# A fused Mamba, cross-attention and FFN layer in fp32 on one core: K and V of the context move into the last batch and the tail of the first pass, and the prologue's loads are reordered

### What is the reference?

```python
def mamba(x):                      # x: 8 x 512 x 512, DI = 1024, 16 states
    xc, res = split(x @ W_in.T)
    u = silu(conv_depthwise_4_taps(xc) + b_conv)
    dt, B, C = split(u @ W_xproj.T)            # 32, 16, 16 columns
    delta = softplus(dt @ W_dt.T + b_dt)
    h_t = exp(delta * A) * h_(t-1) + delta * B * u      # scan over 512 positions
    y = (sum_n h_t * C + u * D) * silu(res)
    return y @ W_out.T
def xattn(q, ctx):                 # ctx: 8 x 77 x 512, 16 heads of 32
    q, k, v = q @ Wq.T + bq, ctx @ Wk.T + bk, ctx @ Wv.T + bv
    return softmax(masked(q k^T / sqrt(32))) v @ Wo.T + bo
def ffn(x):
    xr, xk = mu_r * x + (1 - mu_r) * prev(x), mu_k * x + (1 - mu_k) * prev(x)
    return sigmoid(xr @ W_r.T) * (relu(xk @ W_k.T) ** 2 @ W_v.T)
x = layernorm(x + mamba(x))
x = layernorm(x + xattn(x, ctx))
x = layernorm(x + ffn(x))
```

### What was edited?

K and V of the context are computed in the first pass. `V_SLOTS` names eight steps of its last batch after which TensorE computes V of one batch into bank A, ScalarE copies it out and SyncE stores it to DRAM; K of the first six batches follows for one block of heads in step (5, 5), and for the others, with K of the last two batches, after the last step. There, the output projections of the last batch are also split: all terms but the last channel group come ahead of the last state sums. The weights and the context are loaded into tiles that are no longer needed. `w_q` and the first row of `x1` are loaded into the tile of `diag_b`, which both passes now share, as is `ident`. The second pass loads K and V back, adds the bias of V on GpSimd, and waits for its weights in five parts. In the prologue `w_x` is loaded right behind the third tile of `w_u` with a semaphore of its own, `x_product` comes one turn later, the tiles of `w_u` for the second batch are requested ahead of the rows of C, and the preloaded activation table has another name. At each change of batch, ScalarE's share of `diag_b` is made in other steps (index 4 in the last group of the batch before, indices 5, 6, 7 in steps 0, 1, 2 where they were in 1, 2, 4).

```diff
     SUMS = (6, 7)
     NSUM = len(SUMS)
     BANK_A, BANK_B = 6, 7
+    LAST = NB - 1
+    NK = ctx_t.shape[2] // NB
+    CTX_PARTS = ((0, 3 * NK), (3 * NK, 6 * NK), (6 * NK, NB * NK))
+    V_SLOTS = ((0, 5), (1, 1), (1, 5), (2, 1), (3, 1), (4, 1), (4, 5), (5, 1))
...
+        wv_s = kst = xt[NB % 2]
+        wk_s, ctx_u = u[NB % 2][:, 0:KT], u[NB % 2][:, KT:2 * KT]
+        vst = [w[:].rearrange("p k q -> p (k q)") for w in wu]
+
+        def ctx_part(i):
+            n0, n1 = CTX_PARTS[i]
+            return wx[:].rearrange("p d q -> p (d q)")[:, 0:KT * (n1 - n0)].rearrange("p (k n) -> p k n", k=KT)
+
+        def k_rest(j):
+            w = 2 * NK
+            return vst[j // 3][:, (j % 3) * w:(j % 3 + 1) * w]
...
+            def load_ctx(i):
+                if i == 0:
+                    sp.wait_ge(x_proj, NB)
+                else:
+                    sp.wait_ge(v_proj, 3 * i)
+                n0, n1 = CTX_PARTS[i]
+                sp.dma_start(ctx_part(i), ctx_t[:, :, n0:n1]).then_inc(ctx_loaded[i], 16)
+
+            def load_wv():
+                sp.wait_ge(r_proj, LAST * ND)
+                sp.dma_start(wv_s[:], wv).then_inc(wv_loaded, 16)
+                sp.wait_ge(tap_last, NG)
+                sp.dma_start(bcv[:, 0:KT], bk).then_inc(bk_loaded, 16)
+
+            def load_wk():
+                sp.wait_ge(o2_proj, LAST * TT)
+                sp.dma_start(wk_s, wk).then_inc(wk_loaded, 16)
+                sp.dma_start(ctx_u[:, :, 0:6 * NK], ctx_t[:, :, 0:6 * NK]).then_inc(wk_loaded, 16)
+
+            def store_v(i):
+                sp.wait_ge(v_taken, i + 1)
+                sp.dma_start(v_dram[i], vst[i % 2][0:NK, :]).then_inc(v_stored[i % 2], 16)
+
+            def store_k():
+                for j in range(KT):
+                    sp.wait_ge(k_taken, j + 1)
+                    sp.dma_start(k_dram[:, j, 0:6 * NK], kst[:, j, 0:6 * NK]).then_inc(k_stored, 16)
+                for j in range(KT):
+                    sp.wait_ge(k_taken, KT + j + 1)
+                    sp.dma_start(k_dram[:, j, 6 * NK:], k_rest(j)).then_inc(k_stored, 16)
+
+            def load_next():
+
+                sp.wait_ge(dbu_ready, TOTAL)
+                nq = KT * DM
+                sp.dma_start(shared[:, 0:nq], wq.rearrange("p k q -> p (k q)")).then_inc(next_loaded, 16)
+                sp.wait_ge(stored, 16 * TT)
+                for tb in range(TT):
+                    sp.dma_start(shared[:, nq + tb * DM:nq + (tb + 1) * DM], x1[0, tb * P:(tb + 1) * P, :]
...
             load_first_wu(1)
             for dst, src in first_loads:
                 sp.dma_start(dst[:], src).then_inc(w_loaded, 16)
-            for j in range(2, ND):
+            load_first_wu(2)
+            for dst, src in rest_loads[0:1]:
+                sp.dma_start(dst, src).then_inc(wx_loaded, 16)
+            for j in range(3, ND):
                 load_first_wu(j)
-            for dst, src in rest_loads:
+            for dst, src in rest_loads[1:]:
                 sp.dma_start(dst, src).then_inc(w_rest_loaded, 16)
             for g in range(2):
                 load_wres(g)
             load_xt(1)
             sp.dma_start(wout[:], w_out).then_inc(wout_loaded, 16)
+            for n in range(ND, ND + 2):
+                load_wu(n)
             store_c(0)
             for p in range(NC):
                 load_c(0, p)
-            for n in range(ND, ND + 2):
-                load_wu(n)
...
+                    if d == ND - 1 and b + 2 == NB:
+                        load_ctx(0)
+                        load_wv()
+                    if b == LAST and d < 6:
+                        if d == 3:
+                            load_wk()
+                        for i in range(NB):
+                            if V_SLOTS[i][0] == d:
+                                store_v(i)
+                            if i in (2, 5) and V_SLOTS[i][0] == d:
+                                load_ctx(i // 3 + 1)
...
+            load_next()
+            store_k()
             for tb in range(TT):
                 store(NB - 1, tb)
+            sp.wait_ge(next_loaded, 16 * (TT + 1))
+            for i in range(2):
+                sp.wait_ge(v_stored[i], 16 * (NB // 2))
+            sp.wait_ge(k_stored, 16 * 2 * KT)
...
-                            pe.wait_ge(z2_done, b * TT)
+                            pe.wait_ge(k_taken, 1)
...
+            def v_context(i):
+
+                if i == 0:
+                    pe.wait_ge(wv_loaded, 16)
+                    pe.wait_ge(z1_done, (LAST - 1) * TT + 3)
+                elif i == 4:
+                    pe.wait_ge(z2_done, (LAST - 1) * TT + 2)
+                elif i == 5:
+                    pe.wait_ge(z2_done, (LAST - 1) * TT + 4)
+                else:
+                    pe.wait_ge(v_taken, i)
+                pe.wait_ge(ctx_loaded[i // 3], 16)
+                for kt in range(KT):
+                    m = nc.tensor.matmul(ps[0:NK, BANK_A, :], ctx_part(i // 3)[:, kt, i % 3 * NK:(i % 3 + 1) * NK],
+                                         wv_s[:, kt, :], start=(kt == 0), stop=(kt == KT - 1))
+                m.then_inc(v_proj, 1)
+
+            def k_context(j, bank):
+
+                if j == 0:
+                    pe.wait_ge(v_taken, NB)
+                    pe.wait_ge(wk_loaded, 32)
+                for kt in range(KT):
+                    m = nc.tensor.matmul(ps[:, bank, 0:6 * NK], wk_s[:, kt, j * P:(j + 1) * P], ctx_u[:, kt, 0:6 * NK],
+                                         start=(kt == 0), stop=(kt == KT - 1))
+                m.then_inc(k_proj, 1)
+
+            def k_context_rest(j, bank, n0):
+                for kt in range(KT):
+                    m = nc.tensor.matmul(ps[:, bank, n0:n0 + 2 * NK], wk_s[:, kt, j * P:(j + 1) * P],
+                                         ctx_part(2)[:, kt, :], start=(kt == 0), stop=(kt == KT - 1))
+                m.then_inc(k_proj, 1)
...
+                if b == LAST and (d, k) in V_SLOTS:
+                    v_context(V_SLOTS.index((d, k)))
+                if b == LAST and (d, k) == (5, 5):
+                    k_context(0, BANK_A)
...
                 u_product(j, j % 4, range(KT))
-                if j >= 2:
-                    x_product(0, [j - 2])
-            for j in (ND - 2, ND - 1):
-                x_product(0, [j])
+                if j >= 3:
+                    x_product(0, [j - 3])
+            x_product(0, [ND - 3, ND - 2])
+            x_product(0, [ND - 1])
             pe.wait_ge(w_loaded, 16 * len(first_loads))
-            pe.wait_ge(w_rest_loaded, 16 * len(rest_loads))
+            pe.wait_ge(w_rest_loaded, 16 * (len(rest_loads) - 1))
...
+            pe.wait_ge(scanned, TOTAL)
+            for j in range(1, KT):
+                k_context(j, j - 1)
+            for j in range(3):
+                k_context_rest(j, 3, j * 2 * NK)
+            pe.wait_ge(z1_done, LAST * TT + 3)
+            k_context_rest(3, BANK_A, 0)
+            out_first(LAST, 3, [5])
+            for tb in range(TT):
+                pe.wait_ge(k_taken, (2, 3, 4, 7)[tb])
+                out_second(LAST, tb, tb, range(MOST[tb], ND - 1))
             for k in SUMS:
                 state_sum(NG - 1, k)
             y_transposes(NG - 1)
-            out_first(NB - 1, 3, [5])
             for tb in range(TT):
-                out_second(NB - 1, tb, tb, range(MOST[tb], ND))
+                out_second(LAST, tb, tb, [ND - 1])
...
+                if b == LAST and (d, k - 1) in V_SLOTS:
+                    take_v(V_SLOTS.index((d, k - 1)))
+                if b == LAST and (d, k) == (5, 6):
+                    act.wait_ge(bk_loaded, 16)
...
-                if feeds and d == 7 and k - 1 in (1, 2):
-                    act_diag(b + 1, k - 1)
-                if back and d == 0 and k in (0, 1, 2, 4):
-                    act_diag(b, (4, 5, 6, 6, 7)[k])
+                if feeds and d == 7 and k in (2, 3, 6):
+                    act_diag(b + 1, {2: 1, 3: 2, 6: 4}[k])
+                if back and d == 0 and k < 3:
+                    act_diag(b, k + 5)
+
+            def take_v(i):
+                act.wait_ge(v_proj, i + 1)
+                if i >= 2:
+                    act.wait_ge(v_stored[i % 2], 16 * (i // 2))
+                nc.scalar.copy(vst[i % 2][0:NK, :], ps[0:NK, BANK_A, :]).then_inc(v_taken, 1)
+
+            def take_k(j, bank):
+                act.wait_ge(k_proj, j + 1)
+                nc.scalar.activation(kst[:, j, 0:6 * NK], ps[:, bank, 0:6 * NK], ACT.Identity,
+                                     bias=bcv[:, j:j + 1]).then_inc(k_taken, 1)
+
+            def take_k_rest(j, bank, n0):
+                act.wait_ge(k_proj, KT + j + 1)
+                nc.scalar.activation(k_rest(j), ps[:, bank, n0:n0 + 2 * NK], ACT.Identity,
+                                     bias=bcv[:, j:j + 1]).then_inc(k_taken, 1)
...
-            nc.scalar.preload_act_table_set("softplus_and_others")
+            nc.scalar.preload_act_table_set("softplus")
...
+            for j in range(1, KT):
```

(157 more changed lines are left out.)

9 lines of the change are left out of this document (2 added, 7 removed).

### Where does the old version spend its time?

One profiled execution on the slowest core, in us unless ns is written; L12 is line 12 of the kernel. 1 busy time (PEld: TensorE's weight loads), 2 busy tenths in 40 slices (PEclk: granted clock), 3 DMA queues, 4 the chain that ended last, 5 costly groups with the idle time before them and its releaser, 6 DMA issues. The chain is left out here.

```text
span 2526.6 us, 38368 instructions
## 1 busy us (share of the span) xinstructions
PE 2335.9 (92%) x15232; PEld 1397.4 (55%) x15232; DVE 1841.3 (73%) x2168; ACT 1562.5 (62%) x2597; POOL 1669.1 (66%) x911
## 2 busy tenths in 40 slices
PE   7888999999899999999999988777999999999997
PEld 3565666666566656566656666543445544554543
DVE  4898898898898889889889888751465465366453
ACT  4687787877788778788778787731333433433332
POOL 0798899898899889889989989951332233143130
PEclk9899999999999999999999999888999999999998
DMA  5577978877878877787797787755000000000000
GB/s 189 124 166 152 225 157 178 217 167 160 217 158 183 202 176 161 171 217 160 164 223 165 164 201 155 159 114 209 1 3 32 34 20 15 34 34 1 17 17 17
DMA packets 100225, 325.73 MB, mean 129 GB/s; under 512 B 9424, under 2 KB 43728, under 8 KB 69328
## 3 DMA queue, kind: packets, MB, share of 16 engines
q0 software_dynamic: 27648, 201.34, 40.2%
q1 hardware_dynamic: 72400, 121.95, 14.2%
HBM read 104.89 MB, written 17.04 MB: 48 GB/s over the span
## 5 line engine op out<-in xcount | busy, mean ns | idle before, releaser
L865 POOL TENSOR_TENSOR mamba_ring<-mamba_ring,mamba_c_row 128x1024 f32<-128x1024 f32 x512 | 1277.5, 2646 | 54.8 <-DVE mamba_ring L753 54.4
L753 DVE TENSOR_TENSOR_SCAN mamba_ring<-mamba_ring,ps 128x512 f32<-128x512 f32 x1024 | 1173.9, 1200 | 138.0 <-PE ps L369 134.2
L583 ACT ACTIVATE mamba_ring<-mamba_delta,mamba_a_neg 128x512 f32<-128x512 f32 x1024 | 658.7, 710 | 69.9 <-DMA mamba_ring<-mamba_ring 68.6
L369 PE MATMUL ps<-mamba_diag_b,mamba_v_t 64*128 64x128 f32 x8192 | 589.0, 286 | 75.6 <-DVE mamba_ring L753 70.7
L369 PEld LDWEIGHTS ps<-mamba_diag_b,mamba_v_t 64*128 64x128 f32 x8192 | 505.3, 190 | 267.1 <-issue 139.0
L874 POOL DMA_DIRECT2D mamba_ring<-mamba_ring x192 | 181.5, 946 | 128.1 <-DMA mamba_ring<-mamba_ring 89.5
L1520 POOL TENSOR_TENSOR xf_pr<-xf_pr,xf_top 128x1232 f32<-128x1232 f32 x32 | 75.0, 2343 | 280.9 <-DVE xf_top L1438 280.9
L335 PE MATMUL ps<-mamba_xt,mamba_wres 128*128 128x512 f32 x512 | 242.9, 618 | 0.0
L278 PE MATMUL ps<-mamba_xt,mamba_wu 128*128 128x512 f32 x464 | 218.6, 615 | 9.8 <-DMA mamba_xt<-x_t 5.5
L727 DVE SCALAR_TENSOR_TENSOR mamba_u<-ps,mamba_wcv,mamba_u 128x511 f32<-128x511 f32 (+2 forms) x192 | 142.1, 740 | 84.8 <-ACT mamba_u L548 82.3
L1513 POOL TENSOR_TENSOR xf_xn<-xf_xn,xf_bo_s 128x512 f32<-128x512 f32 x32 | 39.5, 1267 | 204.1 <-PE xf_ps L1088 204.1
(11 more groups left out here) (117 smaller groups left out, 2921.8 us busy)
## 6 DMA issues: line engine op xcount, KB each, us to landing
mamba_ring<-mamba_ring POOLq DMA_DIRECT2D x192, 1024.0 KB, 7.7
mamba_c_row<-c_rows SPq DMA_DIRECT2D x32, 1024.0 KB, 11.7
mamba_wres<-w_res SPq DMA_DIRECT2D x64, 256.0 KB, 4.7
mamba_wu<-w_u SPq DMA_DIRECT2D x58, 256.0 KB, 3.9
mamba_xres<-x SPq DMA_DIRECT2D x32, 256.0 KB, 9.0
x<-mamba_xres SPq DMA_DIRECT2D x32, 256.0 KB, 4.4
xf_xn<-x SPq DMA_DIRECT2D x32, 256.0 KB, 3.9
out<-xf_xn SPq DMA_DIRECT2D x32, 256.0 KB, 2.4
```

Source lines behind the costliest of these rows:

```text
L369: m = nc.tensor.matmul(ps[:, 2 * s + i, tb * P:(tb + 1) * P], v_t[g % 2][i * H:(i + 1) * H, tb * P:(tb + 1) * P], diag_b[i * H:(i + 1) * H ...
L583: a = nc.scalar.activation(ring[:, q % NR, i, :], delta[:, d % EARLY, :], ACT.Exp, scale=a_neg[:, d, 2 * k + i:2 * k + i + 1])
L753: m = nc.vector.tensor_tensor_scan(ring[:, r, i, :], ring[:, r, i, :], both[:, bass.ds(i, T, 2)], 0.0, ALU.mult, ALU.add)
L865: nc.gpsimd.tensor_tensor(ring[:, q % NR], ring[:, q % NR], c_row[:, 2 * k:2 * k + 2, :], ALU.mult).then_inc(c_done, 1)
```

### What were the times without the change?

| | before |
|---|---|
| time, median of 3 runs (lowest to highest) | 2535.44 us (2531.02 to 2536.31) |
| the profiled execution's own time, and its span | 2528.41 us, 2526.6 us |
| TensorE matmul busy | 2335.9 us, 92% of the span |
| VectorE, ScalarE, GpSimd busy | 1841.3, 1562.5, 1669.1 us |
| TensorE and GpSimd busy in 670 to 880 us, in the midst of the first pass | 203.63 and 187.79 of 210 us |
| last L865 of the first pass starts, last store of x1 issued, first instruction of the second pass | 1674.90, 1703.68 to 1708.14, 1710.28 us |
| mean granted TensorE clock | 0.974 of 2.4 GHz |

### What happened to the run time?

Run time went down by 1.7%.

The changed kernel takes 2494.87 us (median; 2485.84 to 2502.55) beside 2535.88 us (2531.02 to 2542.14) of the kernel before on the same chip: 41.0 us less, ratio 0.9826 with a 95% interval of 0.980 to 0.9852. The forecast was 2502 us, between 2487 and 2518. The two profiled executions have spans of 2526.6 and 2493.0 us, 33.6 us apart.

The account below looks back on a forecast made before the run. The prediction took serial work at the second pass's opening as the main saving, and nearly full TensorE and GpSimd in the last batch as the price: -31 - 9 - 5 + 9 + 3 = -33, so 2502 us, range 2487 to 2518.

Parts of the forecast that it names:

- The second pass: Opening of the second pass, serial work up to attention: attention starts 55 to 58 us in instead of 88.7, 31 us saved.
- first queries: Start of the second pass: queries begin 11 us in instead of 37.6 and take 14 to 17 us.
- softmax of the first row: Second pass, from the end of the queries: 28 us instead of 31.9, without K in its midst.
- first attention: Second pass, after queries and softmax: attention starts 55 to 58 us in.
- The prologue: Prologue: waits of 3.97 us for w_x and 4.28 us for w_u go, with slower matmuls behind them; 9 us saved.
- The last batch: Last batch of the first pass: V and the first block of K on nearly full TensorE cost 9 us.
- The tail: Tail of the first pass: K and early projections, some 19 us of work in a 12.24 us gap, cost 3 us.
- The diagonals: Seven changes of batch: earlier diagonals save perhaps 5 us, called the softest term.
- worst case: V not overlapped in the last batch: 31 us added, 15 more in waits and tail; about 2541 us, slower 0.04.

### Why was the prediction right?

**The main cause.** The kernel became 41 us faster (33.6 us between the two profiled spans) because the second pass no longer holds its first queries back. They began 37.6 us into that pass and now begin 10.7 us in; the pass shrank from 816.3 to 783.0 us. Three edits work together there. With K and V out of the pass, but all weights still loaded and awaited at its start, the pass took 807.6 us: 8.7 us of gain, and the kernel 2522.1 us, ratio 0.9939 (0.9913 to 0.9965). With waits in parts added, and the loads in the order in which they are needed, the pass took 786.0 us: 21.6 more, and the kernel 2495.2 us, ratio 0.9845 (0.9828 to 0.9862). With w_q and the first row of x1 also loaded in the first pass it took 783.0 us: 3.0 more. Before the change the computing of K and V ran while the weights came in (the last was issued at 1725.25 us and landed 14.4 us later, the last of the opening V matmuls ended at 1742.87), so taking it out uncovers the loads, and the narrower waits turn most of the room into time. Narrower waits with K and V still in the second pass were not run, so what they would give alone stays open.

| second pass, K and V moved out | w_q, x1 loaded in it | loaded in the first pass |
|---|---|---|
| all engines wait for all weights | 807.6 us, queries 34.8 us in | 800.6 us, 30.4 us in |
| waits in parts | 786.0 us, 13.5 us in | 783.0 us, 10.7 us in |

**The second pass, forecast 31 us of gain; 33.3 measured.** The forecast that the first queries begin 11 us in held (10.7). That the softmax of the first row, freed of K's matmuls, takes 28 us from the end of the queries held too: 27.3 us, from 1736.79 (1720.67 + 16.12) to 1764.12 (1761.87 + 2.25). TensorE came from a wait and its queries took 16.12 instead of 14.00 us, within the 14 to 17 forecast. These terms add up to 53 to 56 us until the first attention; the forecast wrote 55 to 58, and 54.3 were measured, 34.3 less than the 88.6 of before where it had 31. It did not separate the three edits, and did not say that K and V hid the loads.

**The prologue, forecast 9 us; 10.6 measured** to the first scan of the second batch. TensorE's two idle times, of 3.97 us for w_x and of 4.28 us for w_u, are gone; 3.9 of the 10.6 us are there at the very first scan (58.3 to 54.4 us). In the six other kernels with this prologue that scan came at 254.5 to 259.2 us, so 8.5 to 13.2 us earlier than before. The prologue was not run alone.

**The last batch, forecast 9 us of cost; 9.2 measured.** It took 192.1 us from first to last scan, 201.3 with V and the first block of K in it, and 192.1 again when they were left out of the changed kernel. In the six kernels that have V there it took 197.0 to 204.1 us, so 4.9 to 12.0 more than before. The forecast argued from TensorE being nearly full. Of that the clock part is seen: V's matmuls take 30.9 us and K's 3.4, and TensorE's busy time is only 20.4 us more than without them (185.4 of 201.3 us at a granted clock of 0.99, 165.0 of 192.1 us at 0.93), as other matmuls got shorter, those of the gate from 674 to 605 ns on average. But the cost is not spread over the batch: the fifth group of channels takes 28.6 us with V and 21.1 without, 7.5 more, and the seven others together 1.7 more. The last part of the context is requested at 1580.16 us, and TensorE stands idle for 2.76 us until it lands; then it takes 5.33 us for eight matmuls of V, and VectorE waits 6.30 us for its next input. In the six kernels TensorE waits 2.7 to 8.2 us there and the group takes 28.5 to 34.6 us. The forecast charged no wait for a load in this batch, so it is in part luck that its size was right. A kernel that requests this load earlier was not run.

**The tail, forecast 3 us of cost; 9.1 measured.** This is the term that was mis-sized, threefold. The sum weighed K's matmuls and the early projections against TensorE's gap of 12.24 us, and left out what the same change puts on the DMAs: w_q and x1 are requested while the last two summing DMAs are still to come. With these loads held back until the last of those had landed, GpSimd's wait fell from 9.26 to 4.20 us and the tail from 45.8 to 39.8 us. Some 3.6 of these 6.0 us lie ahead of the last state sums, and 2.4 behind them, where the eight output matmuls took 6.09 us at a granted clock of 0.59 after the wait, and 3.70 us at 1.00 without it. In the three kernels without early loads in this place the tail took 39.8, 39.8 and 40.3 us, in the four with them 42.4 to 47.3 (the lowest and the highest of these have the changed kernel's code in the tail). With K and V left out and the early loads kept it still took 44.0 us. The forecast 3 us are near what K's work and the reordered projections cost without these loads (39.8 against 36.7). The early loads thus cost 6.0 us in the tail (4.9 by the means of the two groups of kernels) and give 3.0 us in the second pass; requested only behind the last summing DMA they left the second pass at 784.4 us and cost the tail nothing that shows. The kernel that loads both at the start of the second pass took 2495.2 us, ratio 0.9845 (0.9828 to 0.9862), which can't be told from the changed one's 0.9826 (0.980 to 0.9852).

**The diagonals, forecast 5 us of gain; not settled.** With the old order alone put back the kernel took 2501.78 us, ratio 0.9857 (0.9832 to 0.9881) against 0.9826 (0.980 to 0.9852). The seven changes of batch, each from the first scan of the last group of one batch to that of the second group of the next, take 386.1 and 390.0 us in the two kernels with the old order, and 377.6 to 391.5 us, 383.5 on average, in the six with the new one. That fits 5 us and does not show it.

**Why the sum still came out.** In part by luck, as errors of several terms cancelled. By the profiled spans the forecast of 33 us met 33.6: the tail cost 6 us more than forecast, the second pass gave 2 more, the prologue 1.6 more and the stretch between prologue and last batch 3 more (8.0 for 5). The median fell by 7 us more than the spans, as the profiled execution of before, 2528.41 us, lay below the 2531.02 to 2542.14 us of the timed ones. The forecast of 2502 us is 7 us high, inside its range; which stage those 7 us belong to can't be read, as only one execution of each kernel was traced. The forecast's worst case, V and K added in full with 15 us more and nothing from prologue and diagonals, was given as 2541 us; its own terms (-31 + 31 + 15) add up to 2550. It did not come: V and K together cost 9.2 us in the last batch.

### What carries over to other kernels?

When work is taken out of a stage, look up in the DMA rows what landed under it: here 24 us of matmuls (10.07 of K, 13.90 of V) hid the weights, and moving them alone was worth 8.7 us of 33.3. Look at the waits together with the move: once K and V were out, a wait for all weights cost 21.6 us, while loading two tensors in the stage before gave 3.0 us there and took 6.0 in that stage, whose end hung on other DMAs; issued behind the last of those, the same loads kept the gain. Where work moves into a full stage, look too at when its own inputs are requested: one late load stood in the group that carried 7.5 of the 9.2 us. Before filling an engine's gap, ask what ends the gap and whether the new work's transfers share it.

### What was not expected of the hardware?

A small VectorE instruction takes up to twelve times its usual time at some changes of batch. `make_diag` multiplies two SBUF tiles and takes 0.66 us as a rule, and 8.1 us at most. The rows of its line in the changed kernel, and VectorE and GpSimd at one of the changes:

```profile
L905 DVE TENSOR_TENSOR shared<-mamba_eye,mamba_b_col x22: 658/665/7541, 49.1 to 1453.0; 128x512 f32<-128x512 f32 x22
```

```profile
1034.08 2.33 DVE L916 TENSOR_TENSOR_SCAN mamba_ring<-mamba_ring,ps 128x512 f32<-128x512 f32 x2 [0.34 <-PE ps L456]
1036.33 7.46 DVE L905 TENSOR_TENSOR shared<-mamba_eye,mamba_b_col 128x512 f32<-128x512 f32 x1
1043.71 3.43 DVE L916 TENSOR_TENSOR_SCAN mamba_ring<-mamba_ring,ps 128x512 f32<-128x512 f32 x3
```

```profile
1034.73 2.67 POOL L1028 TENSOR_TENSOR mamba_ring<-mamba_ring,mamba_c_row 128x1024 f32<-128x1024 f32 x1
1037.04 1.58 POOL L1020 TENSOR_TENSOR mamba_v<-mamba_delta,mamba_u 128x512 f32<-128x512 f32 x1
1038.27 4.96 POOL L1028 TENSOR_TENSOR mamba_ring<-mamba_ring,mamba_c_row 128x1024 f32<-128x1024 f32 x2
1042.87 1.19 POOL L1037 DMA_DIRECT2D mamba_ring<-mamba_ring  x1
```

The instruction ends at 1043.79 us, after GpSimd's unbroken row of multiplications ended at 1043.23 and it went over to issuing a DMA. The Trainium skill, page "SBUF — State Buffer", section "Who interferes with whom", says that a VectorE instruction with two SBUF inputs contends with a GpSimd instruction that reads SBUF, and that the order of issue decides which of two blocks. The traces agree with that: from the second batch on, each of the 26 long ones in the eight traces began while a GpSimd multiplication was under way (1.60 us into it at 1036.33), and none of the 86 short ones did, though 30 of these overlap one that began after them. Here the wait lasted over several GpSimd instructions in a row. That the port is the cause was not tested by a run. The scans, which take one input from PSUM, keep their 1.2 us beside the same GpSimd work.

Such a long instruction came two to four times in each of the eight traces, after different numbers of batches: at 240.7, 647.7, 1056.2 and 1259.6 us before the change (7.5, 7.3, 4.45 and 3.37 us), at 230.4 and 1036.3 us after it (7.54 and 7.46 us). The change of batch into the fourth batch took 51.7 to 52.4 us in the four kernels where it met none and 58.5 to 60.7 us in the four where it met one. That one change differs by 6.8 us between the two profiles, whose middles of the first pass differ by 8.0. Scatter of this kind may be one reason why a term below some 5 us could be read here from a stage of the trace but not from the medians.
